# Moving half of a probability exchange to GpSimd, an accumulating transfer behind it, and reordering turns and products between attention steps

## The chip, the cores and the metric

The kernel runs on one core of a Trainium2 chip (trn2). A NeuronCore has a matrix engine (TensorE, PE in the profile), a vector engine (VectorE, DVE), a scalar engine (ScalarE, ACT), GpSimd (POOL) and a queue engine that only issues transfers here (SyncE, SP). The metric is the device time of one execution in microseconds (us), the median of several executions.

## The reference, cut to what matters

Eight batches of 512 tokens with 512 features. Each goes through a layer norm, causal cross-attention with 16 heads of 32, a residual, a second layer norm, a low-rank feed-forward network, and a residual:

```python
def _L0_xattn_ref(q, k, v, Wq, bq, Wk, bk, Wv, bv, Wo, bo):
    qh = _split_heads(q @ Wq.T + bq); kh = _split_heads(k @ Wk.T + bk); vh = _split_heads(v @ Wv.T + bv)
    scores = einsum('bhqd,bhkd->bhqk', qh, kh) / sqrt(32)
    attn = softmax(where(causal, scores, -inf))
    return merge_heads(attn @ vh) @ Wo.T + bo

x = x + _L0_xattn_ref(layernorm(x), ctx, ctx, Wq, bq, Wk, bk, Wv, bv, Wo, bo)
# ffn: gelu((x @ U1) @ V1 + b1) @ U2 @ V2 + b2
x = x + _L0_ffn_ref(layernorm(x), U1, V1, b1, U2, V2, b2)
```

All is float32. The kernel keeps that precision by splitting each operand into a rounded high part and a low part, and by making three products (high by high, high by low, low by high) of each pair.

## The kernel before, in words

The kernel is one program in two phases. The attention phase takes up the first 770 us of the profiled span, the feed-forward phase the rest; only the attention phase is touched by the change.

**Slots.** A batch has 4 groups g of 4 heads, a group has 3 units u of query and key tiles: u = 0 is the last query tile against all 512 keys, u = 1 the third tile against 384 keys, u = 2 the two first tiles (256 and 128 keys). So a batch has 12 slots (g, u). In each slot TensorE makes the scores into PSUM (`scores`), VectorE adds the causal mask and takes row minima (`minima`, line 729), and ScalarE makes the exponentials and their sums (`exps`, line 591). TensorE can begin the scores of the next slot only when all exponentials of this one are done (`pe.wait_ge(exp_done, n * HG)`), as both use the same four PSUM banks.

**Turning and weighing.** Probabilities must be turned (keys onto partitions) before they weigh the values. Those of u = 2 are turned on TensorE (`turn`, line 988). Those of u = 0 and u = 1 are turned in 32 x 32 blocks on VectorE (`turn_blocks`, line 720, from `probs_wide` into `halfway`), and the blocks then change places over partitions by transfers from `halfway` to `turned`: the exchange. It is 16 transfers for each of the two units, all 16 pairs (i, j) of 32-partition quarters, listed in `PAIRS`. Each is 64 KB for u = 0 and 48 KB for u = 1. `BY_POOL = (4, 5)` says how many of the 16 GpSimd issues (line 523); SyncE issues the others (line 420). TensorE weighs a group with `weigh` (lines 1003, 1008) one group later: u = 0 in the first slot of the next group, right behind that slot's scores, and u = 2 and u = 1 in its second slot. `weigh` waits for all 16 transfers of its unit.

**Work between.** Between its scores and the next slot TensorE does other work, in an order that `made_in(kind, g)` writes out by hand: the products (`product`, line 892) and the turns of tokens (`tokens`, line 917) that prepare the next batch and finish the last one. Keys are ("c", t), ("x", t): turn of a tile of the context or of the normalised tokens, four transposes; ("q", n), ("k", n), ("v", t): projections, 12 matmuls; ("o", t): output projection of the batch before, 12 matmuls. `pieces` cuts this list into halves of slots by the weights `SHARES`, with a transpose counted 1 and a matmul of a product 2. A batch is of kind "first", "mid" (six of the eight) or "last".

**The ring.** All this work, the turned probabilities ("t", slot, j) and the spread denominators ("m", g) go through a ring of three PSUM banks. A bank is claimed in the order in which banks were given back by TensorE, and TensorE waits (`claim`) until ScalarE or VectorE has emptied it. Turned tokens are emptied by ScalarE (high part, line 574) and then VectorE (low part, line 705); an "o" tile by VectorE alone, which adds the residual (`out_tile`, line 741); q, k and v by ScalarE. The "m" bank is claimed behind the first piece that ends in the first half of u = 1. ScalarE and VectorE empty a half's banks at fixed places of their own order: VectorE behind the minima of the slot (first half) and behind the turning (second half).

**Queues.** SyncE's order in a group is: exchange 0, exchange 1; in group 0 the load of the next tokens (`xbuf`) ahead of exchange 0 and the load of the next context between the two; in group 1 the stores of the finished batch; in group 2 a broadcast of 1 MB into `xres`. GpSimd's order is: spread the reciprocals (line 514), exchange 0, in group 3 an accumulating transfer of 1 MB that adds x to `xres` (line 538, `accum_op=ALU.add`), `attn_lo` (line 518), exchange 1. The result of the accumulating transfer is read by `out_tile`, in group 1 of the next batch or in the tail. VectorE's order in u = 1 of group 0: minima, first half, scaling of the attention output (line 785), turning, second half, statistics of two token tiles of the next batch (`tile_stats`, line 694).

Of the kernel before, what the change touches and what calls it, by code (L numbers as in the profile page):

```python
# [8 lines left out]
ALU = mybir.AluOpType  # L9
# [4 lines left out]
P = 128  # L14
# [65 lines left out]
def attention_phase(nc, kept, x, ctx_in, Wq, bq, Wk, bk, Wv, bv, Wo, bo, x1_dram, U1, V1, b1, U2, V2, b2):  # L80
# [3 lines left out]
    with ExitStack() as ctx:  # L84
# [33 lines left out]
        xres = kept.xres  # L118
# [46 lines left out]
        x_loaded = sem("x_loaded")  # L165
# [42 lines left out]
        TURNS = 3  # L208

        PAIRS = [(i, (i + d) % Q) for d in range(Q) for i in (0, 2, 1, 3)]  # L210
        BY_POOL = (4, 5)

        def blocks(j):

# [6 lines left out]
        def made_in(kind, g):  # L221


            if g == 0:
                if kind == "first":
                    return keys("V") + [("K", 1), ("Q", 1)] + keys("w")
                return [("q", 2), ("k", 2), ("q", 3), ("k", 3)]
            if g == 1:
                if kind == "first":
                    return [("q", 2), ("k", 2), ("bo", 0), ("q", 3), ("k", 3)] + keys("c")  # L230
                if kind == "last":
                    return keys("o")
                return [("o", 0), ("c", 0), ("o", 1), ("c", 1), ("o", 2), ("c", 2), ("c", 3), ("o", 3)]
            if kind == "last":
                return [("d", g * UNITS + u) for u in range(UNITS)]
            if g == 2:
                return [("v", 0), ("x", 0), ("x", 1), ("v", 1), ("x", 2), ("x", 3), ("k", 0), ("q", 0)]
            return [("q", 1), ("k", 1), ("v", 2), ("v", 3)]

        def matmuls(key):  # L240
            return 4 if key[0] in "cxw" else 15 if key[0] == "d" else NK * len(TERMS)
# [239 lines left out]
        @block.gpsimd  # L481
        def _(pool):
            pool.memset(ident[:, :], 0.0).then_inc(const_step, 1)
            pool.wait_ge(const_step, 1)
            pool.affine_select(out=ident[:, :], in_=ident[:, :], compare_op=ALU.not_equal, fill=1.0,
                               base=0, pattern=[[-1, P]], channel_multiplier=1).then_inc(ident_made, 1)
            pool.memset(minus_half[:, :], -0.5).then_inc(const_step, 1)
            pool.memset(causal_add[:, :], 0.0).then_inc(const_step, 1)
            pool.memset(ones_row[:, :], 1.0).then_inc(const_step, 1)
            pool.wait_ge(const_step, CONSTS)  # L490
            pool.affine_select(out=causal_add[:, 3 * P:S], in_=causal_add[:, 3 * P:S], compare_op=ALU.is_ge, fill=-MASKED,
                               base=0, pattern=[[-1, P]], channel_multiplier=1).then_inc(const_step, 1)

            def rstds(done, means=True):

                wait_apart(pool, const_step, CONSTS, mv_done, done * NT + NT)
                if means:
                    if done:
                        pool.wait_ge(normed, done * NT)
                    pool.tensor_scalar(mean_neg[:, :], mv[:, :, 0], -1.0, None, ALU.mult).then_inc(mean_negated, 1)  # L500
                pool.tensor_scalar(varp[:, :], mv[:, :, 1], EPS, None, ALU.add).then_inc(var_done, 1)
                pool.wait_ge(var_done, done + 1)
                pool.tensor_tensor(rstd[:, :], varp[:, :], minus_half[:, :], ALU.pow).then_inc(rstd_done, 1)
                if means:
                    pool.wait_ge(rstd_done, done + 1)
                    pool.wait_ge(mean_negated, done + 1)
                    pool.tensor_tensor(mean_scaled[:, :], mean_neg[:, :], rstd[:, :], ALU.mult).then_inc(mean_done, 1)

            def spread_rden(n):

                if not (isinstance(n, int) and n == 1):
                    wait_apart(pool, const_step, CONSTS, attn_ready, n - 1)
                wait_apart(pool, const_step, CONSTS, recip_done, n)
                pool.tensor_copy(rden_rep, rden[:, :, :].rearrange("p h t -> p t h").unsqueeze(3).to_broadcast([P, NT, HG, HD])).then_inc(rden_spread, 1)  # L514

            def attn_lo(grp, g):
                pool.wait_ge(attn_rounded, grp + 1)
                pool.tensor_tensor(attnT[:, 1, g, :], attn[:, :], attnT[:, 0, g, :].bitcast(FP32), ALU.subtract).then_inc(attn_ready, 1)

            def exchange(grp, u):  # L520
                exchange_ready(pool, grp, u)
                for i, j in PAIRS[-BY_POOL[u]:]:
                    pool.dma_start(arrived(u, i, j), turned_block(u, i, j)).then_inc(exchanged_pool[u], 16)  # L523

            rstds(0)

            def step(b, kind, odd=None):
                for g in range(NG):
                    grp = b * NG + g
                    begun = not (kind == "first" and g == 0)  # L530
                    if begun:
                        spread_rden(grp)
                    if g == 1 and kind != "last":
                        rstds(b + 1)
                    exchange(grp, 0)
                    if g == 3:
                        pool.wait_ge(xres_set, b * 16 + 16)
                        pool.dma_start(xres[:, :, :], x[bass.ds(b, 1), :, :].rearrange("a (t p) d -> p (a t) d", p=P),
                                       accum_op=ALU.add).then_inc(residual_ready, 16)
                    if begun and g != 1:  # L540
                        attn_lo(grp - 1, (g - 1) % NG)
                    exchange(grp, 1)
                    if begun and g == 1:
                        attn_lo(grp - 1, 0)

            unrolled(step)
            rstds(B, False)

# [132 lines left out]
        def _(dve):  # L681
# [11 lines left out]
            def tile_stats(t):  # L693
                nc.vector.bn_stats(stats[:, t, :], xbuf[:, t, :]).then_inc(stats_done, 1)
# [48 lines left out]
            def reciprocals(n):  # L743

                dve.wait_ge(exp_done, n * UNITS * HG)
                if n > 1:
                    dve.wait_ge(rden_spread, n - 1)
                nc.vector.reciprocal(rden[:, :, :], den[:, (n - 1) % 2, :, :]).then_inc(recip_done, 1)  # L748
# [16 lines left out]
            def step(b, kind, odd=None):  # L765
# [11 lines left out]
                for slot in range(SLOTS):  # L777
# [10 lines left out]
                        turned_out(b, kind, slot, banks - 1)  # L788
                    if u == 0 and begun:
                        reciprocals(grp)  # L790
                    if u < 2:
                        turn_blocks(b, g, u)
                    empty(g, u, 1)
                    if kind == "first" and slot == 1:
                        for k in range(NK):
                            dve.wait_ge(bv_rounded, k + 1)
                            nc.vector.tensor_scalar(bv_rep[:, 1, k, :], bv_rep[:, 0, k, :].bitcast(FP32), bvc[:, k:k + 1], -1.0,
                                                    ALU.subtract, ALU.mult).then_inc(bv_split, 1)
                    if g == 0 and kind != "last" and u:
                        if u == 1:  # L800
                            dve.wait_ge(x_loaded, b * 16 + 32)
                        tile_stats(2 * u - 2)
                        tile_stats(2 * u - 1)
                    if g == 0 and kind != "last" and u == 2:
                        mean_and_variance(b + 1)
                    if kind == "last" and slot > FF_SLOT:
# [644 lines left out]
```

## Time and profile before

| | |
|---|---|
| median of 3 runs | 1033.38 us (1033.35 to 1037.36) |
| profiled execution, own time | 1031.01 us |
| its span | 1029.2 us |
| PE busy | 922.8 us (90%) |
| DVE busy | 692.2 us (67%) |
| ACT busy | 642.7 us (62%) |
| POOL busy | 249.3 us (24%) |
| granted TensorE clock, mean | 0.978 |

The busy shares say which engine has least slack, but not what a slot waits for. For that the reader takes the timeline of TensorE: the start of each `score_ps` group marks a slot, and a bracket at the end of a row tells how long the engine sat idle before it and what released it. "issue" there is time for which the view shows no releaser.

### The profile page before, as it was taken

The numbers are of one execution on the slowest core, as the hardware profiler recorded it, in microseconds if no ns is written. First come the engines' busy times: TensorE is split into PE (matmuls) and PEld (weight loads), VectorE is DVE, ScalarE is ACT, GpSimd is POOL, SyncE is SP. The second block draws the span as 40 slices with busy tenths as digits, with TensorE's granted clock in tenths as the row PEclk, the third lists the DMA queues.
The fourth block names the chain that finished last, engine by engine and source line by source line (L and its number), as shares of the span: only waits on it lengthen the run. The fifth ranks groups of instructions, "written<-read, shape, count | busy, mean of one in ns | idle before, by whom it ended". The sixth has DMA issues, their size and how long they took to land. (4 is left out here: it accounts for less than half of the span.)

```text
span 1029.2 us, 20498 instructions
## 1 busy us (share of the span) xinstructions
PE 922.8 (90%) x7205; PEld 702.6 (68%) x7205; DVE 692.2 (67%) x1880; ACT 642.7 (62%) x1683; POOL 249.3 (24%) x424
## 2 busy tenths in 40 slices
PE   5998899889989898998989898896579999999998
PEld 5776676667667676666766676675467777877776
DVE  5667668667657876765876677576735766676654
ACT  4567566656655765665666566565416667767665
POOL 1122323333233232323324232333301011100000
PEclk9999999999999999999999999999889999999999
DMA  8243764565466556456546645575826347654446
GB/s 286 56 117 73 156 166 114 132 170 142 123 152 159 139 129 164 131 138 167 143 127 148 167 126 123 120 195 149 180 72 164 109 117 144 164 132 114 103 94 131
DMA packets 90922, 142.43 MB, mean 138 GB/s; under 512 B 22466, under 2 KB 34242, under 8 KB 90692
## 3 DMA queue, kind: packets, MB, share of 16 engines
q1 hardware_dynamic: 73156, 108.08, 39.1%
q0 software_dynamic: 17664, 33.05, 16.0%
q8 instruction: 57, 0.93, 0.4%
q14 instruction: 45, 0.37, 0.1%
HBM read 65.55 MB, written 16.78 MB: 80 GB/s over the span
## 5 line engine op out<-in xcount | busy, mean ns | idle before, releaser
L729 DVE CUSTOM_DVE_ANT_0 score_ps<-score_ps,causal_add 128x128 f32<-128x128 f32 (+3 forms) x512 | 232.8, 522 | 90.2 <-PE score_ps L981 90.2
L591 ACT ACTIVATE probs_wide<-score_ps,shift 128x512 f32<-128x512 f32 (+1 forms) x256 | 160.0, 644 | 81.2 <-DVE shift L729 81.2
L523 POOL DMA_DIRECT2D turned<-halfway x288 | 143.8, 516 | 113.6 <-DVE halfway L720 99.7
L720 DVE STREAM_TRANSPOSE halfway<-probs_wide 128x512 f32<-128x512 f32 (+1 forms) x256 | 140.4, 604 | 0.3 <-ACT probs_wide L591 0.3
L591 ACT ACTIVATE probs_last<-score_ps,shift 128x256 f32<-128x256 f32 (+1 forms) x256 | 104.3, 428 | 51.7 <-DVE shift L729 51.7
L1282 DVE TENSOR_TENSOR hT<-gelu,hT 128x512 fp32r<-128x512 f32 x128 | 88.0, 690 | 70.0 <-ACT hT L1269 69.7
L1262 ACT ACTIVATE gelu<-psf,b1c 128x512 f32<-128x512 f32 x128 | 88.1, 688 | 49.0 <-PE psf L1403 45.3
L981 PE MATMUL score_ps<-k,q 32*128 32x512 f32 (+3 forms) x1024 | 97.5, 473 | 23.0 <-ACT probs_wide L591 14.8
L892 PE MATMUL ring<-xnT,wqT 128*128 128x512 f32 x384 | 105.6, 412 | 6.2 <-DVE xnT L705 6.2
L1412 PE MATMUL psf<-hT,wkT 128*128 128x512 f32 x384 | 108.7, 399 | 2.3 <-DVE hT L1282 1.8
L1403 PE MATMUL psf<-pT,wqT 128*128 128x512 f32 x384 | 109.5, 401 | 0.0
L892 PE MATMUL ring<-wvT,cxT 128*128 128x512 f32 x384 | 96.1, 400 | 9.7 <-DVE xnT L705 9.7
L579 ACT ACTIVATE turned<-ring 128x512 f32<-128x512 f32 x64 | 35.4, 596 | 102.6 <-PE ring L988 102.4
L1003 PE MATMUL out_ps<-turned,vc 128*32 128x128 f32 x1792 | 67.1, 292 | 35.7 <-issue 21.9
L892 PE MATMUL ring<-cxT,wkT 128*128 128x512 f32 x384 | 95.4, 397 | 0.0
L892 PE MATMUL ring<-woT,attnT 128*128 128x512 f32 x348 | 89.6, 403 | 6.4 <-DVE xres L741 6.4
L1003 PEld LDWEIGHTS out_ps<-turned,vc 128*32 128x32 f32 x1792 | 52.3, 117 | 61.1 <-issue 58.3
L892 PEld LDWEIGHTS ring<-wvT,cxT 128*128 128x128 f32 x384 | 69.8, 188 | 27.0 <-DVE xnT L705 11.3
L1412 PEld LDWEIGHTS psf<-hT,wkT 128*128 128x128 f32 x384 | 71.1, 188 | 24.0 <-DVE hT L1282 7.7
L892 PEld LDWEIGHTS ring<-xnT,wqT 128*128 128x128 f32 x384 | 70.3, 193 | 24.9 <-DVE xnT L705 9.0
L514 POOL COPY attn<-rden 128x512 f32<-128x512 f32 x31 | 18.9, 609 | 271.2 <-DVE rden L748 271.2
L981 PEld LDWEIGHTS score_ps<-k,q 32*128 32x128 f32 x1024 | 43.4, 184 | 59.0 <-ACT probs_wide L591 35.6
(127 smaller groups left out, 1481.4 us busy)
## 6 DMA issues: line engine op xcount, KB each, us to landing
turned<-halfway SPq DMA_DIRECT2D x384, 64.0 KB, 2.4
turned<-halfway SPq DMA_DIRECT2D x352, 48.0 KB, 2.0
xbuf<-in_x_dram SPq DMA_DIRECT2D x8, 1024.0 KB, 5.5
vc<-in_ctx_dram SPq DMA_DIRECT2D x8, 1024.0 KB, 6.7
turned<-halfway POOLq DMA_DIRECT2D x128, 64.0 KB, 2.3
xres<-x_scratch SPq DMA_DIRECT2D x8, 1024.0 KB, 8.3
xres<-in_x_dram POOLq DMA_DIRECT2D x8, 1024.0 KB, 9.9
x_scratch<-xres SPq DMA_DIRECT2D x32, 256.0 KB, 2.6
```

What stands on the lines that cost most here:

```text
L523: pool.dma_start(arrived(u, i, j), turned_block(u, i, j)).then_inc(exchanged_pool[u], 16)
L579: nc.scalar.activation(turned_last[:, j, :], bank(kind, ("t", slot, j))[:, :], ACT.Copy).then_inc(leaves(kind, ("t", slot, j)), 1)
L591: done = nc.scalar.activation(probs[u][:, h, c0:c1], score_ps[:, h, c0:c1], ACT.Exp, scale=-1.0, bias=shift[:, par, h, i:i + 1], accum_out ...
L720: nc.vector.transpose(halfway[u][:, :, h, :, :].rearrange("p j k c -> p k j c"), probs[u][:, h, 0:(NT - u) * P].rearrange("p (k j c) -> p ...
L729: done = nc.vector.tensor_tensor_reduce(out=score_ps[:, h, c0:c1], in0=score_ps[:, h, c0:c1], in1=causal_add[:, S - (c1 - c0):S], scale=1. ...
L892: done = nc.tensor.matmul(ps[:, :], terms[n][0], terms[n][1], start=(n == 0 and key[0] != "bo"), stop=(n == len(terms) - 1))
L981: done = nc.tensor.matmul(score_ps[:, h, c0:c1], q4[rows, g, qt * P:(qt + 1) * P], k4[rows, g, 0:c1 - c0], start=True, stop=True)
L1003: done = nc.tensor.matmul(out.rearrange("p (i c) -> p i c", i=Q), values, turned[u][:, :, h, kt, :], start=(kt == 0), stop=(kt == qt))
L1262: nc.scalar.activation(gelu[:, m % RING, :], h_ps[m % BANKS][:, :], ACT.Gelu_apprx_tanh, bias=b1c[:, m:m + 1]).then_inc(gelu_done, 1)
L1282: return nc.vector.tensor_tensor(out, whole, hi_half.bitcast(FP32), ALU.subtract)
L1403: done = nc.tensor.matmul(h_ps[m % BANKS][:, :], v1[:, i, m * P:(m + 1) * P], pT[:, j % 2, i2, :], start=(n == 0), stop=(n == 2))
L1412: done = nc.tensor.matmul(q_ps[:, :], u2[:, w, n, :], hT[:, n % RING, a, :], start=(n == 0 and i == 0), stop=(n == NF - 1 and i == 2))
```

## The change

Four edits. GpSimd issues 9 and 8 of the 16 transfers of the two units, in place of 4 and 5. The accumulating transfer of group 3 goes behind GpSimd's share of exchange 1 and behind `attn_lo`. The written order of turns and products alternates in groups 1 (kind "mid"), 2 and 3; q0 moves from the end of group 2 to the start of group 3, and v2 from group 3 to group 2. VectorE takes the token statistics in group 0 ahead of the turning.

```diff
-        BY_POOL = (4, 5)
+        BY_POOL = (9, 8)
...
-                return [("o", 0), ("c", 0), ("o", 1), ("c", 1), ("o", 2), ("c", 2), ("c", 3), ("o", 3)]
+                return [("c", 0), ("o", 0), ("c", 1), ("o", 1), ("c", 2), ("o", 2), ("c", 3), ("o", 3)]
...
             if g == 2:
-                return [("v", 0), ("x", 0), ("x", 1), ("v", 1), ("x", 2), ("x", 3), ("k", 0), ("q", 0)]
-            return [("q", 1), ("k", 1), ("v", 2), ("v", 3)]
+                return [("v", 0), ("x", 0), ("v", 1), ("x", 1), ("v", 2), ("x", 2), ("k", 0), ("x", 3)]
+            return [("q", 0), ("v", 3), ("q", 1), ("k", 1)]
...
                     exchange(grp, 0)
-                    if g == 3:
-                        pool.wait_ge(xres_set, b * 16 + 16)
-                        pool.dma_start(xres[:, :, :], x[bass.ds(b, 1), :, :].rearrange("a (t p) d -> p (a t) d", p=P),
-                                       accum_op=ALU.add).then_inc(residual_ready, 16)
                     if begun and g != 1:
                         attn_lo(grp - 1, (g - 1) % NG)
                     exchange(grp, 1)
                     if begun and g == 1:
                         attn_lo(grp - 1, 0)
+                    if g == 3:
+                        pool.wait_ge(xres_set, b * 16 + 16)
+                        pool.dma_start(xres[:, :, :], x[bass.ds(b, 1), :, :].rearrange("a (t p) d -> p (a t) d", p=P),
+                                       accum_op=ALU.add).then_inc(residual_ready, 16)
...
                     if u == 0 and begun:
                         reciprocals(grp)
+                    if g == 0 and kind != "last" and u:
+                        if u == 1:
+                            dve.wait_ge(x_loaded, b * 16 + 32)
+                        tile_stats(2 * u - 2)
+                        tile_stats(2 * u - 1)
                     if u < 2:
                         turn_blocks(b, g, u)
                     empty(g, u, 1)
...
-                    if g == 0 and kind != "last" and u:
-                        if u == 1:
-                            dve.wait_ge(x_loaded, b * 16 + 32)
-                        tile_stats(2 * u - 2)
-                        tile_stats(2 * u - 1)
```

## Rows read from the trace of the kernel before

**Rows 1.** Waits of TensorE, 60 to 700 us: total us, times, longest us.

```profile
PE out_ps L1003 <- issue: 20.0, 7, 3.4
PE ring L892 <- DVE xnT L705: 15.9, 14, 1.4
PE ring L892 <- DVE xres L741: 6.4, 6, 1.1
PE score_ps L981 <- ACT probs_last L591: 3.9, 6, 0.7
```

**Rows 2.** Timeline of TensorE across a batch's start: start us, us, work, idle before.

```profile
477.00 1.14 PE L981 MATMUL score_ps<-k,q 32*128 32x512 f32 x8
480.76 1.56 PE L1003 MATMUL out_ps<-turned,vc 128*32 128x128 f32 x32 [2.62 <-issue]
...
487.58 0.93 PE L981 MATMUL score_ps<-k,q 32*128 32x384 f32 x8
```

**Rows 3.** Windows: stretch, length, busy us by engine, granted clock, DMA share, GB/s.

```profile
483.00:485.00 2.00, 2.00 (x10) 1.82 (x9) 0.00 (x0) 1.34 (x3) 0.00 (x0) 0.59 0.37 87
```

**Rows 4.** Transfers issued in 471:473 us, then the page's medians: KB, us to landing.

```profile
turned<-halfway SPq DMA_DIRECT2D x3, 64.0 KB, 6.4
...
turned<-halfway SPq DMA_DIRECT2D x384, 64.0 KB, 2.4
...
xres<-in_x_dram POOLq DMA_DIRECT2D x8, 1024.0 KB, 9.9
```

**Rows 5.** Timeline of the two issuing queues, 395 to 510 us.

```profile
401.20 7.49 SPq L420 DMA_DIRECT2D turned<-halfway  x12
...
466.42 17.76 SPq L420 DMA_DIRECT2D turned<-halfway  x23
...
468.77 1.42 POOL L538 DMA_DIRECT2D xres<-in_x_dram  x1
```

**Rows 6.** GpSimd's exchange transfers: ns min/median/max of an issue.

```profile
L523 POOL DMA_DIRECT2D turned<-halfway x288: 496/498/1066, 40.5 to 738.8; - x144
```

**Rows 7.** Timeline of TensorE, starts of the slots of groups 1 to 3.

```profile
412.52 1.14 PE L981 MATMUL score_ps<-k,q 32*128 32x512 f32 x8 [0.67 <-ACT probs_last L591]
...
419.11 0.93 PE L981 MATMUL score_ps<-k,q 32*128 32x384 f32 x8 [0.19 <-ACT probs_wide L591]
...
425.80 0.94 PE L981 MATMUL score_ps<-k,q 32*128 32x256 f32 x16
426.67 3.02 PE L892 MATMUL ring<-woT,attnT 128*128 128x512 f32 x12
...
434.62 1.14 PE L981 MATMUL score_ps<-k,q 32*128 32x512 f32 x8
...
441.20 0.93 PE L981 MATMUL score_ps<-k,q 32*128 32x384 f32 x8 [0.18 <-ACT probs_wide L591]
...
449.37 0.94 PE L981 MATMUL score_ps<-k,q 32*128 32x256 f32 x16
...
457.93 1.14 PE L981 MATMUL score_ps<-k,q 32*128 32x512 f32 x8
```

**Rows 8.** Timeline of VectorE and ScalarE in groups 0 and 1.

```profile
406.59 1.24 DVE L694 BATCH_NORM_STATS2 stats<-xbuf 128x6 f32<-128x512 f32 x2
...
421.14 0.65 DVE L741 TENSOR_TENSOR xres<-ring,xres 128x512 f32<-128x512 f32 x1
...
423.21 0.59 DVE L729 CUSTOM_DVE_ANT_0 score_ps<-score_ps,causal_add 128x384 f32<-128x384 f32 x1
...
423.55 0.60 ACT L574 ACTIVATE cxT<-ring 128x512 fp32r<-128x512 f32 x1
```

**Rows 9.** Timeline of TensorE in the tail of the attention phase.

```profile
748.92 1.94 PE L1003 MATMUL out_ps<-turned,vc 128*32 128x128 f32 x32 [11.72 <-DMA turned<-halfway]
...
755.73 0.86 PE L1003 MATMUL out_ps<-turned,vc 128*32 128x128 f32 x24 [2.11 <-DMA turned<-halfway]
```

**Rows 10.** Timeline of SyncE's queue in the tail.

```profile
730.62 23.73 SPq L420 DMA_DIRECT2D turned<-halfway  x23
```

## The prediction

> **What bounds the kernel now.** I read the page's busy shares first (PE 90%, no other engine over 67%), then the waits of TensorE, then its timeline slot by slot, and last the two issuing queues. The waits [rows 1] show four kinds of stall in the attention phase: seven waits of `weigh` (2.9 us each, 20.0 in all), fourteen of a product for a ring bank or an xnT part (15.9), six of an "o" product for a bank (6.4), and six of the scores for exponentials behind the slot with statistics (3.9). The timeline puts each at a fixed place of the batch, so a term below is "so much per batch, so many batches". For a slot I write T for its start, and all slots run from scores to scores.
>
> The seven are the first slot of a batch. In [rows 2] it goes from 477.00 to 487.58, 10.58 us. The same slot of a group without the stall is 441.20 - 434.62 = 6.58 [rows 7]. Of the 4.00 between, 2.62 is idle and about 1.38 is work at a lower clock: the granted clock right behind the idle is 0.59, the 1.2 GHz level [rows 3]. What `weigh` waits for is exchange 0 of group 3. In another group SyncE issues its 12 transfers in 7.49 us, 0.62 each, and one lands in 2.4 [rows 4, 5], so about 10 us. In group 3 the 23 of both exchanges take 17.76, 0.77 each, and those issued in 471:473 land in 6.4. The accumulating megabyte is issued at 468.77, in the midst of exchange 0, and lands in 9.9 [rows 4, 5].
>
> **Part 1: accumulating transfer behind exchange 1, and the new shares.** SyncE's share of exchange 0 becomes 7 x 0.62 = 4.3 us, GpSimd's 9 x 0.50 = 4.5 [rows 5, 6]. From 466.4 exchange 0 has landed at about 466.4 + 4.5 + 2.4 = 473.3, and `weigh` wants it at 477.0 + 1.1 = 478.1. The stall goes with 4.8 us to spare, and even the 12 transfers of before would make it (476.3) without the accumulation. In groups 0 to 2 nothing waited for the exchange, so there the new shares gain nothing. GpSimd's `attn_lo` then starts up to 2.5 us later if its input is there, which nothing on TensorE's path waits for; the accumulation used to stand there for 1.42. SyncE's loads and stores that follow come some 4 us earlier.
> What is late next: exchange 1 of group 3. Its share on GpSimd starts behind `attn_lo` and ends near 477, the accumulation is issued at 477 to 478.5 and lands near 488. The second slot's `weigh` wants exchange 1 at T + 8.1 = 485.1, and by 479.5 it has landed. The accumulation now lies beside the load of the next tokens; its reader comes a group later. Gain: 4.00 x 7 = 28.0. Bounds: 0 if the delay only moves to exchange 1, and 28.0 + 7 x (3.4 - 2.62) = 33.5 if each wait were like the longest [rows 1]. I take 28.0, from the row.
>
> The Trainium skill (DMA: Bandwidth & Descriptors, Issuing engines are not separate DMA queues) says that transfers issued by several engines interleave on the same DMA engines, so that spreading them saves only issue time. The 6.4 against 2.4 us [rows 4] agrees: another queue's megabyte delays SyncE's transfers. By that rule the new shares alone would bring nothing in steady state, which is my term for groups 0 to 2 as well.
>
> **Part 2: group 2 and 3 order, seven batches.** v1 claimed the bank of x0, whose low part VectorE writes only behind the minima; now v1 follows x0 at once and claims the bank of v0, long empty. The second slot of group 2, 449.37 - 441.20 = 8.17, then holds the same work as that of group 1 (scores, two weighings, two token turns, "m", 12 matmuls), 425.80 - 419.11 = 6.69 [rows 7]: gain 1.48. The third slot, 457.93 - 449.37 = 8.56, had x2, x3, k0 and then q0, which waits for all of xnT; now v2, x2, k0, x3. That is the content of group 1's third slot, 434.62 - 425.80 = 8.82 less its stall 6.4/6 = 1.07 [rows 1], 7.75: gain 0.81. q0 now starts about 2.9 us behind x3, and x3 costs ScalarE 0.60 and VectorE 0.65 [rows 8] by T + 1.7: no wait. Group 1's second slot has as many exponentials and turns and starts without waiting, so they fit. Sum 2.29 x 7 = 16.0; bounds 0 (ScalarE or VectorE take over) and 15.9 + 1, the stalls of [rows 1] and what their ends cost.
>
> **Part 3: group 1 order, six batches.** Here alternating hurts, as I follow the ring. First slot: c0 comes first, so ScalarE has its high part (0.60, [rows 8]) between exponentials 0, 1 and 2, 3. That slot ends with the exponentials (TensorE already waits 0.19, [rows 7]), so 6.59 becomes about 7.15: +0.55. Second slot: o0 ends there, then "m" and c1, then o1, which claims the bank of o0. VectorE empties o0 only behind the slot's minima. These end at 423.80, T + 4.7 [rows 7, 8], in the new order at about T + 4.55; with `out_tile` (0.65) o1 can start at T + 5.2, where TensorE is ready at T + 3.5. Then 12 matmuls, 3.0 [rows 7] with an overlap at the end: the slot takes 8.15 in place of 6.69: +1.5. Third slot: o3 claimed the bank of o2; now it claims that of c2, emptied at about T + 4.8 where TensorE comes at T + 4.9. The 1.07 goes: 7.75. Net +1.0 per batch, 6 x 1.0 = 6.0 lost. Bounds: a gain of 6.4, if only the old stall goes, and a loss of 12.3, if only the two new ones come.
>
> **Part 4: statistics ahead of turning.** Two tiles are 1.24 us [rows 8]. VectorE has both ahead of the next minima in either order, so those start at the same time and the 0.65 wait for exponentials (3.9 / 6, [rows 1]) stays. Behind them exchange 1 of group 0 starts 1.24 later, covered: it is wanted some 20 us on. In u = 2 there is no turning. Cost 0; without that cover 1.24 x 7 = 8.7, and at best 3.9 gained.
>
> **Part 5: tail.** The last group's exchange is waited for with nothing beside it: 11.72 and 2.11 us [rows 9]. SyncE's 23 issues take 23.73 us there, 1.03 each [rows 10], as they queue behind loads for the next phase. With 15 in place of 23, 8 x 1.03 = 8.2 are saved if the rate stays. At the other end both waits go whole, 13.8, since the loads ahead of the exchange come earlier and the rate comes near 0.62. If only exchange 0's five fewer issues count, 5.2. I take 9, nearest the first. The accumulation follows GpSimd's 17 issues from 730.6 on, so it is issued by about 741 of the old time and lands near 751. `out_tile` wants it behind 48 matmuls of 3.0/12 that follow the second wait, 755.7 - 9 + 12 = 759: a margin of 8.
>
> **Sum.** 28.0 + 16.0 - 6.0 + 0 + 9 = 47.0. Against the profiled execution's own 1031.0 that gives 984.0; the median of the runs is 2.4 above it, so 986.4, and I say 986. The feed-forward phase is untouched.
>
> **Rivals.**
> A. The batch-start stall only moves. The accumulation and the token load, two megabytes, now run together with exchange 1 of group 3, and the second slot waits for that. For it: landings go from 2.4 to 6.4 beside one megabyte [rows 4]. Against: exchange 1 is issued ahead of both and has 5 us. Price: the 28 gone, 1014.
> B. ScalarE or VectorE become the bound where TensorE's stalls go: x1's and x3's low parts now stand between VectorE's turning and the next minima, 0.65 each. Price: the 16 of part 2 gone, 1002.
> C. Group 1 costs nothing or gains: 986 - 6 = 980, or 974 with the whole 6.4.
> D. Slower: GpSimd's issue is stretched. Place: its 9 issues of exchange 0. There are 11.7 us from the end of turning (466.4) to `weigh` (478.1), less 2.4 to land: it decides from 9.3 / 9 = 1.03 us an issue, in 28 groups. At 1.3 it costs 28 x (11.7 + 2.4 - 11.7) = 67 us against 47 gained: 1053. For it: the longest issue of before is 1.066; against: the median is 0.498 and the minimum 0.496, beside a VectorE that is 67% busy [rows 6].
> E. Nothing moves, as another stall takes each place in turn: 1033.
>
> To D belongs a rule of the Trainium skill (SBUF — State Buffer, 🔬 SBUF: two separate sides): VectorE instructions in a two-port mode lock GpSimd out of the port by which it writes descriptors, so such transfers are issued late. The trace doesn't bear this out, by the row just given; by the rule alone this change would come out as D.
>
> **How the numbers follow.** Chances: forecast 0.65, A 0.12, B 0.09, C 0.07, D 0.05, E 0.02. Range 974 to 1012: C's end below, nearly to A's above, with the bounds of parts 3 and 5 (about 7 each way) inside. Under 0.5% (5 us) this kernel can't be told from no change. Faster 0.92 (forecast, A, B, C, less 0.01), same 0.03 (E and that), slower 0.05 (D).
>
> **What would show it.** In the changed profile: the first slot of a batch 6.6 us, with no `weigh` wait and no clock of 0.6 behind it (part 1); the second and third slots of group 2 at 6.7 and 7.75; group 1's three at 7.15, 8.15 and 7.75, with a wait of an "o" product for `xres` line 741 now in the second slot, 1.7 us; the wait for `probs_last` unchanged at 0.65; the tail's two waits shortened by 9 together. GpSimd's issue median at 0.50. The forecast is wrong if `weigh` still waits at batch starts, or if the scores wait for exponentials in group 2 by more than 0.3.

## The result, and the profile after

The changed kernel takes 974.05 us (median of 4 runs, 969.83 to 975.31) against 1033.41 (1033.35 to 1037.36), ratio 0.941 with a 95% interval of 0.937 to 0.945. The forecast was 986: right in direction and in most of its mechanism, but 12 us short of a change of 59. The median of 974.05 stands at the very lower end of the range of 974 to 1012, and by the ratio (0.941 of 1033.4 is 972.4) the change went beyond it.

The profiled execution of after has a span of 973.5 us, 55.7 less than before. The waits of TensorE in the attention phase, in the view and window of [rows 1]:

```profile
PE score_ps L981 <- ACT probs_wide L591: 17.4, 32, 1.9
PE score_ps L981 <- ACT probs_last L591: 7.4, 7, 3.5
PE ring L892 <- DVE xres L741: 7.0, 6, 1.2
PE out_ps L1003 <- DMA turned<-halfway: 3.0, 2, 1.9
```

Two rows of [rows 1] are gone: the seven waits of `weigh` at batch starts and the fourteen of products for `xnT` line 705. The six waits for `xres` line 741 are still there, 1.2 us each where they were 1.1, but at another place. The waits for `probs_wide` grew from 8.4 us to 17.4. Most of that is the view's: in after the window to 700 us takes in four waits of the last batch, 1.00 to 1.9 us each, which stand behind 700 us in before. Part is group 1, whose second slot now begins behind a wait of 0.62 where it was 0.19. The timeline of TensorE in after, to be held against [rows 2] and [rows 7]; first group 1 and group 2 of a mid batch, then the start of the next:

```profile
388.92 1.14 PE L981 MATMUL score_ps<-k,q 32*128 32x512 f32 x8 [0.68 <-ACT probs_last L591]
...
396.00 0.93 PE L981 MATMUL score_ps<-k,q 32*128 32x384 f32 x8 [0.62 <-ACT probs_wide L591]
...
398.87 0.60 PE L856 MATMUL ring<-ident,attn 128*128 128x128 f32 x4
399.31 0.60 PE L917 MATMUL ring<-ident,vc 128*128 128x128 f32 x4
401.08 3.03 PE L892 MATMUL ring<-woT,attnT 128*128 128x512 f32 x12 [1.18 <-DVE xres L741]
404.04 0.94 PE L981 MATMUL score_ps<-k,q 32*128 32x256 f32 x16
...
408.16 0.60 PE L917 MATMUL ring<-ident,vc 128*128 128x128 f32 x4
408.98 3.02 PE L892 MATMUL ring<-woT,attnT 128*128 128x512 f32 x12 [0.22 <-DVE cxT L705]
411.92 1.14 PE L981 MATMUL score_ps<-k,q 32*128 32x512 f32 x8
...
418.52 0.93 PE L981 MATMUL score_ps<-k,q 32*128 32x384 f32 x8 [0.19 <-ACT probs_wide L591]
...
425.04 0.94 PE L981 MATMUL score_ps<-k,q 32*128 32x256 f32 x16
...
428.79 0.60 PE L917 MATMUL ring<-ident,xbuf 128*128 128x128 f32 x4
429.14 2.99 PE L892 MATMUL ring<-cxT,wkT 128*128 128x512 f32 x12
431.97 0.60 PE L917 MATMUL ring<-ident,xbuf 128*128 128x128 f32 x4
...
451.60 1.14 PE L981 MATMUL score_ps<-k,q 32*128 32x512 f32 x8
452.67 1.08 PE L1003 MATMUL out_ps<-turned,vc 128*32 128x128 f32 x32
...
458.19 0.93 PE L981 MATMUL score_ps<-k,q 32*128 32x384 f32 x8 [0.43 <-ACT probs_wide L591]
```

At the batch start `weigh` follows the scores at once (452.67 behind 451.60) and takes 1.08 where it took 1.56 in [rows 2]; the slot is 458.19 - 451.60 = 6.59 against 10.58. Group 1 shows the loss that the prediction worked out: "m" and a token turn behind o0, and o1 waiting 1.18 for the bank that VectorE empties at line 741. The tail, against [rows 9]:

```profile
693.52 1.08 PE L1003 MATMUL out_ps<-turned,vc 128*32 128x128 f32 x32 [1.12 <-DMA turned<-halfway]
695.01 1.53 PE L988 MATMUL ring<-ident,probs_last 128*128 128x128 f32 x12 [0.41 <-ACT probs_last L591]
698.44 0.86 PE L1003 MATMUL out_ps<-turned,vc 128*32 128x128 f32 x24 [1.89 <-DMA turned<-halfway]
699.23 5.96 PE L962 MATMUL score_ps<-woT,attnT 128*128 128x512 f32 x18
```

Adding up all slots of both traces, from scores to scores, gives where the 55.7 came from. The lengths are read from the timeline of TensorE over the whole attention phase; the rows above show one of each kind.

| place | before, us | after, us | gained | predicted |
|---|---|---|---|---|
| first slots of batches 1 to 7 | 74.8 | 46.2 | 28.6 | 28.0 |
| group 2, second slots (7) | 57.2 | 45.7 | 11.5 | 10.4 |
| group 2, third slots (7) | 59.8 | 52.2 | 7.6 | 5.7 |
| group 1 of six mid batches | 132.4 | 138.1 | -5.7 | -6.0 |
| first slot of group 2, last batch | 8.6 | 6.6 | 2.0 | 0 |
| from the last slot's scores to the end | 295.5 | 284.6 | 10.9 | 9 |
| all other slots | | | 0.8 | 0 |
| sum | | | 55.7 | 47.0 |

The feed-forward phase is the same in both: 258.4 us from its first transposes to the end (770.80 and 715.07 to the ends of the spans).

### The profile page after: what moved, and what is told of

Its sections match the earlier page's. It is cut to its first block and busy times, and to the rows that moved or that the text cites. A ratio compares the mean times of both kernels' runs of the same rounds, so it can differ in the third digit from the quotient of the medians.

```text
span 973.5 us, 20498 instructions
## 1 busy us (share of the span) xinstructions
PE 910.6 (94%) x7205; PEld 694.7 (71%) x7205; DVE 689.3 (71%) x1880; ACT 642.2 (66%) x1683; POOL 374.5 (38%) x680
## 5 line engine op out<-in xcount | busy, mean ns | idle before, releaser
L523 POOL DMA_DIRECT2D turned<-halfway x544 | 268.1, 503 | 100.3 <-DVE halfway L720 82.4
L1262 ACT ACTIVATE gelu<-psf,b1c 128x512 f32<-128x512 f32 x128 | 88.3, 690 | 48.8 <-PE psf L1403 45.1
L892 PE MATMUL ring<-wvT,cxT 128*128 128x512 f32 x384 | 98.1, 402 | 0.0
L981 PEld LDWEIGHTS score_ps<-k,q 32*128 32x128 f32 x1024 | 43.1, 183 | 59.5 <-ACT probs_wide L591 36.9
L1234 POOL DMA_DIRECT2D y<-x_scratch x8 | 10.7, 1332 | 194.6 <-DMA y<-in_L_ffn_b_dram 194.6
L892 PEld LDWEIGHTS ring<-cxT,wkT 128*128 128x128 f32 x384 | 70.9, 188 | 14.4 <-issue 0.2
L1403 PEld LDWEIGHTS psf<-pT,wqT 128*128 128x128 f32 x384 | 69.9, 188 | 15.0 <-DVE pT L1282 0.2
L892 PEld LDWEIGHTS ring<-wvT,cxT 128*128 128x128 f32 x384 | 69.2, 188 | 15.6 <-issue 1.3
## 6 DMA issues: line engine op xcount, KB each, us to landing
xres<-in_x_dram POOLq DMA_DIRECT2D x8, 1024.0 KB, 12.2
```

Of the source, the lines that this page charges most:

```text
L892: done = nc.tensor.matmul(ps[:, :], terms[n][0], terms[n][1], start=(n == 0 and key[0] != "bo"), stop=(n == len(terms) - 1))
L981: done = nc.tensor.matmul(score_ps[:, h, c0:c1], q4[rows, g, qt * P:(qt + 1) * P], k4[rows, g, 0:c1 - c0], start=True, stop=True)
L1262: nc.scalar.activation(gelu[:, m % RING, :], h_ps[m % BANKS][:, :], ACT.Gelu_apprx_tanh, bias=b1c[:, m:m + 1]).then_inc(gelu_done, 1)
L1403: done = nc.tensor.matmul(h_ps[m % BANKS][:, :], v1[:, i, m * P:(m + 1) * P], pT[:, j % 2, i2, :], start=(n == 0), stop=(n == 2))
```

## Experiments

All were timed against the kernel before on the same chip; its 25 runs over the four sessions go from 1028.6 to 1037.4, median 1033.5. "Changed kernel" is the kernel after, 974.05.

**The two edits of the exchange, each undone and each alone.** acc_back undoes the move of the accumulation, old_shares the shares; only_acc and only_shares make one of the two edits in the kernel before.

```diff
# acc_back, on the changed kernel
                     exchange(grp, 0)
+                    if g == 3:
+                        pool.wait_ge(xres_set, b * 16 + 16)
+                        pool.dma_start(xres[:, :, :], x[bass.ds(b, 1), :, :].rearrange("a (t p) d -> p (a t) d", p=P),
+                                       accum_op=ALU.add).then_inc(residual_ready, 16)
...
-                    if g == 3:
-                        pool.wait_ge(xres_set, b * 16 + 16)
-                        pool.dma_start(xres[:, :, :], x[bass.ds(b, 1), :, :].rearrange("a (t p) d -> p (a t) d", p=P),
-                                       accum_op=ALU.add).then_inc(residual_ready, 16)
# old_shares, on the changed kernel
-        BY_POOL = (9, 8)
+        BY_POOL = (4, 5)
```

> The changed kernel with the accumulating transfer back in its old place, between GpSimd's shares of exchange 0 and exchange 1 of group 3; the shares stay 9 and 8. Theory 1 (the stall came of the accumulation colliding with exchange 0 while SyncE still issued its 12 transfers): now all 16 transfers of exchange 0 are issued within 4.5 us, so the accumulation meets exchange 1 alone, which has until the second slot. First slots of a batch stay at 6.6 us, no wait of weigh over 0.5; the tail is 0 to 4 us longer; 974 to 979 us. Theory 2 (the place of the accumulation decides by itself, whoever issues the exchange): seven first slots go back to about 10.6, so 974 + 28 = 1002 us.

> The changed kernel with the shares 4 and 5 again; the accumulation stays behind exchange 1. Theory 1: the 12 transfers of SyncE take 7.5 us without the accumulation, exchange 0 has landed by 476.3 of the old time against 478.1 wanted, so first slots stay at 6.6. Exchange 1 (11 issues of SyncE behind) is now nearer its limit, at most 1 us of wait in each second slot. The tail loses 4 to 8 us, and the group 1 to 2 wait of the last batch (2 us, behind the feed-forward loads) comes back: 980 to 991 us. Theory 3 (the shares removed the stall, the accumulation's place did not): 974 + 28 = 1002 us or more.

> The kernel before with one edit: the accumulation behind exchange 1. Theory 1: the seven first slots lose their 4.1 us each, 28.6 in all, the tail gains little (0 to 4): 1001 to 1006 us. Theory 3 (shares): stays at 1033 within 5.

> The kernel before with one edit: GpSimd issues 9 and 8. Theory 1 says that this alone also removes the stall of the first slots, as exchange 0 is issued before the accumulation starts: 28.6 for the slots, 2 for the last batch's group 1, 5 to 11 for the tail: 992 to 998 us. Theory 2 (place of the accumulation): only the tail and the last batch gain, 1020 to 1026 us.

| | accumulation in its old place | accumulation behind exchange 1 |
|---|---|---|
| shares 4 and 5 | 1033.4 (before) | only_acc 1012.6, ratio 0.978 (0.974 to 0.982) |
| shares 9 and 8 | only_shares 993.8, ratio 0.961 (0.957 to 0.964) | - |

and with the other edits in: acc_back 980.1 (0.948, 0.945 to 0.951), old_shares 1006.4 (0.974, 0.970 to 0.978), against 974.05 with both.

Theory 2 falls: acc_back's first slots are all 6.6 and it lost 6 us, not 28; only_shares removed the stall by itself. Theory 3 falls too: with the old shares and the accumulation moved, the first slots are 6.6 as well. Either edit removes the stall of the first slot. But old_shares and only_acc were 15 and 7 us slower than the upper ends of my expectations (acc_back 1 us), and their traces show why. TensorE in only_acc at a batch start, then SyncE and GpSimd there:

```profile
466.18 1.14 PE L981 MATMUL score_ps<-k,q 32*128 32x512 f32 x8
...
472.76 0.93 PE L981 MATMUL score_ps<-k,q 32*128 32x384 f32 x8 [0.43 <-ACT probs_wide L591]
...
476.59 0.86 PE L1003 MATMUL out_ps<-turned,vc 128*32 128x128 f32 x24 [2.11 <-DMA turned<-halfway]
...
482.61 0.94 PE L981 MATMUL score_ps<-k,q 32*128 32x256 f32 x16
```

```profile
455.57 18.05 SPq L420 DMA_DIRECT2D turned<-halfway  x23
...
464.69 1.42 POOL L543 DMA_DIRECT2D xres<-in_x_dram  x1
```

The first slot is clean, and the second one waits 2.11 for exchange 1 and takes 482.61 - 472.76 = 9.85 us, where after has 5.95, in part at the lower clock. That is rival A, the stall that moves, in part: this slot is the longest of the eight of its kind. The eight take 59.5 us in only_acc, 48.8 in before and 47.8 in after, so 10.7 of the 28.6 gained in the first slots came back, and another 3.6 in the tail; the third slots of group 0 gave 2.2. The accumulation stands behind GpSimd's share of exchange 1, which ends at 464.7, but SyncE issues its own share until 473.6. So with the old shares it still runs into exchange 1. That it is the accumulation which delays the second slot is shown by tiny_acc below, which has the old shares without the megabyte: there the second slots of group 0 in batches 1 to 7 are all 5.96. The same holds for old_shares, which has 56.3 us in its second slots; but half of what it lost against the changed kernel, 14.1 of 28.0 in the profiled executions, is the tail (298.7 against 284.6). With the new ones SyncE is done when the accumulation is issued. The queues in after, in the same place:

```profile
440.99 10.53 SPq L420 DMA_DIRECT2D turned<-halfway  x15
451.68 0.46 SPq L411 DMA_DIRECT2D xbuf<-in_x_dram  x1
...
452.26 1.42 POOL L543 DMA_DIRECT2D xres<-in_x_dram  x1
```

All of exchange 1 is issued by 452.3, and then the two megabytes go, 8 us ahead of the next exchange.

The Trainium skill (DMA: Bandwidth & Descriptors, Issuing engines are not separate DMA queues) says that more issuing engines save only the time to issue. The runs agree as to what is saved: 18 us of SyncE's issues at a batch start in only_acc against 10.5 in after. But the gain was larger than that saving at any one place: only_shares is 40 us faster than before (37.1 between the profiled executions). Of these 28.6 are the first slots, where what was issued late met the megabyte, 4.2 the tail, and 3.3 the last batch's group 2; the slots of the other groups 1, 2 and 3 didn't change.

**Is it the accumulation's bytes?** tiny_acc is the kernel before with 2 KB accumulated in place of 1 MB; it leaves the residual out of nearly all of the first output.

```diff
-                        pool.dma_start(xres[:, :, :], x[bass.ds(b, 1), :, :].rearrange("a (t p) d -> p (a t) d", p=P),
+                        pool.dma_start(xres[:, 0:1, 0:4], x[bass.ds(b, 1), :, :].rearrange("a (t p) d -> p (a t) d", p=P)[:, 0:1, 0:4],
                                        accum_op=ALU.add).then_inc(residual_ready, 16)
```

> The kernel before with the accumulating transfer cut to 4 columns of one tile (2 KB in place of 1 MB), in its old place; the residual is therefore left out of the first output for all other elements. Theory 1 (its bytes on the DMA engines delay exchange 0, not its issue on GpSimd): the seven first slots fall to 6.6 us, no clock dip, 28.6 us; the tail gains up to 8: 996 to 1004 us. Rival (the issue on GpSimd, or the wait for the broadcast in front of it, holds the exchange): stays above 1025.

1000.5 us, ratio 0.967 (0.965 to 0.970). The first slots fall to 6.6 with the shares and the order as before. GpSimd still issues the transfer at the same place, though in 0.97 us and not 1.42, and this comes behind its own share of exchange 0. So it was the megabyte's traffic. The tail did not gain, against my expectation:

```profile
716.46 1.94 PE L1003 MATMUL out_ps<-turned,vc 128*32 128x128 f32 x32 [11.37 <-DMA turned<-halfway]
```

```profile
694.13 5.12 SPq L474 DMA_DIRECT2D vc<-x_scratch  x4
699.30 0.78 SPq L475 DMA_DIRECT2D b1c<-in_L_ffn_b_dram  x1
700.18 21.72 SPq L420 DMA_DIRECT2D turned<-halfway  x23
```

11.37 us of waiting without the accumulation against 11.72 with it [rows 9]: in the tail exchange 0 waits for SyncE's issues, which stand behind two megabytes (the broadcast into `xres` and the four loads of `vc`) and the b1 load. There the shares are what counts: in only_shares this wait is 1.62. The accumulation's place counts for exchange 1 of the tail: in acc_back the second `weigh` waits 7.30 us (7.44 in only_shares), in after 1.89. That is the 6 us of acc_back, whose tail is 6.5 longer.

**The order of the turns and products.** g23_old takes the order of groups 2 and 3 from before, g1_old that of group 1; g1_new is a third order.

```diff
# g1_new, on the changed kernel; g1_old and g23_old have the lists of before
-                return [("c", 0), ("o", 0), ("c", 1), ("o", 1), ("c", 2), ("o", 2), ("c", 3), ("o", 3)]
+                return [("o", 0), ("c", 0), ("o", 1), ("c", 1), ("o", 2), ("c", 2), ("o", 3), ("c", 3)]
```

> The changed kernel with the written order of groups 2 and 3 as before. The prediction's part 2 said 16.0 us for these edits; the slots of the changed trace say 7 x (1.64 + 1.09) = 19.1. Theory S (slots add up): 974 + 19 = 993 us, 990 to 996. Theory C (part of the gain of the whole is a better granted clock, not slots): more than 996.

> The changed kernel with group 1 of a mid batch in its old order. Ring theory (the new order makes o1 wait for the bank of o0 in the second slot and puts a token turn's high part between exponentials in the first): group 1's slots go from 7.08, 8.02, 7.91 back to 6.59, 6.69, 8.8, so 6 x 0.93 = 5.6 us faster, 968 us. Rival (alternating pays everywhere, as the slots of group 2): slower by 0 to 6, 974 to 980.

> The changed kernel with a third order in group 1: o0 c0 o1 c1 o2 c2 o3 c3. By the ring, o3 then claims the bank of c1, long empty, and o1 that of o0, a whole turn and a slot border behind it. Ring theory: slots of 6.59, 6.69 and 7.5, 20.8 us in place of 23.0, so 6 x 2.2 = 13 us faster than the changed kernel: 961 us (958 to 964). Rival (ScalarE or VectorE bound the third slot, since c3's halves stand at its end): the third slot stays near 7.9 or the first slot of group 2 grows by 0.5 or more: 964 to 968.

g23_old 992.1 (0.962, 0.959 to 0.964), 18 us more: theory S. Its slots of group 2 are 19.2 longer, its tail 1.9 shorter. g1_old 966.6 (0.937, 0.935 to 0.940), 7 us less: the alternation of group 1 was a loss, 5.6 in the slots of group 1. g1_new 959.1 (0.929, 0.927 to 0.932), 15 less than the changed kernel, 13 expected: 13.6 in the slots of group 1, and a tail 1.9 shorter. TensorE in group 1 of g1_new:

```profile
382.03 1.14 PE L981 MATMUL score_ps<-k,q 32*128 32x512 f32 x8 [0.64 <-ACT probs_last L591]
...
388.62 0.93 PE L981 MATMUL score_ps<-k,q 32*128 32x384 f32 x8 [0.20 <-ACT probs_wide L591]
...
395.32 0.94 PE L981 MATMUL score_ps<-k,q 32*128 32x256 f32 x16
396.18 3.02 PE L892 MATMUL ring<-woT,attnT 128*128 128x512 f32 x12
399.04 0.60 PE L917 MATMUL ring<-ident,vc 128*128 128x128 f32 x4
399.39 3.01 PE L892 MATMUL ring<-woT,attnT 128*128 128x512 f32 x12
402.25 0.60 PE L917 MATMUL ring<-ident,vc 128*128 128x128 f32 x4
402.77 1.14 PE L981 MATMUL score_ps<-k,q 32*128 32x512 f32 x8
...
685.26 4.39 PE L962 MATMUL score_ps<-woT,attnT 128*128 128x512 f32 x18
```

Three slots of 6.59, 6.70 and 7.45, without a bracket on any product. The last row is the tail, behind a wait of 1.64 us for the exchange: 18 matmuls in 4.39 us, where after takes 5.96 behind a wait of 1.89. The granted clock was 1.00 from 685 to 688 us here, and 0.64 from 699 to 702 in after. That is 1.6 of the 1.9 by which the tails differ. It is not the order in group 1: best_stats_u2 below has the same order and takes 6.00. What brings the clock down in one tail and not in another stays open.

**The statistics.** stats_back puts them behind the turning again in the changed kernel; old_shares_stats_back does so with the old shares; best_stats_u2 is g1_new with all four tiles behind the minima of u = 2.

```diff
# best_stats_u2, on g1_new
-                    if g == 0 and kind != "last" and u:
-                        if u == 1:
-                            dve.wait_ge(x_loaded, b * 16 + 32)
-                        tile_stats(2 * u - 2)
-                        tile_stats(2 * u - 1)
...
+                    if g == 0 and kind != "last" and u == 2:
+                        dve.wait_ge(x_loaded, b * 16 + 32)
+                        for t in range(NT):
+                            tile_stats(t)
                     if g == 0 and kind != "last" and u == 2:
                         mean_and_variance(b + 1)
```

> The changed kernel with the statistics behind the turning again. Theory: VectorE does the same work ahead of the next minima, 0 within 1 us, 974. Rival: exchange 1 of group 0 starts 1.24 us earlier and something waits for it, or the wait for the load of x used to be hidden: 3 to 9 us either way.

> The changed kernel with the shares 4 and 5 and with the statistics behind the turning. With the old shares alone it took 1006 us, and there VectorE waited for the load of x ahead of the statistics (2.44 us at 470.66 to 473.10), so the turning and the next minima stood behind that wait. Theory L (the statistics' place costs something only where the load is late): the exchange and the minima still wait for the statistics, but turning is ahead of the load's wait; the wait of TensorE for probs_last in the third slot goes from up to 2.45 back towards 0.65, 999 to 1004 us. Rival (the second slot's weigh wait is all of the loss of the old shares): no change, 1006 within 2.

> The kernel with the third order of group 1 (959 us) and with all four statistics behind the minima of u = 2 in group 0, none in u = 1. VectorE sits idle 2.06 us ahead of the next slot's minima there, and the two tiles more take 1.24. So the next minima don't move and those of u = 2 start 1.24 us earlier: the third slot of group 0 goes from 7.28 to 6.55, 0.7 x 7 = 5 us: 954 us (953 to 956). Rival (VectorE then comes late for the next slot, or GpSimd's rstds do): no gain, 959.

stats_back 973.2 (0.943, 0.940 to 0.946): nothing, as predicted. old_shares_stats_back 1001.4 (0.966, 0.961 to 0.971), 5 less than old_shares. Where the load is late, VectorE of old_shares shows the cost of a wait set ahead of the turning:

```profile
473.10 1.29 DVE L694 BATCH_NORM_STATS2 stats<-xbuf 128x6 f32<-128x512 f32 x2 [2.44 <-DMA xbuf<-in_x_dram]
```

In the changed kernel this wait doesn't occur, but for the very first load. With the statistics back behind the turning the waits of VectorE for this load fall from 9.3 us, six waits, to 0.6, one wait (the first load left out), and the third slots of group 0 are 9.0 us shorter in sum, as theory L says. But its second slots are 4.9 longer (9.5 us at two batch starts where old_shares has 6.6 and 6.8), and the two profiled executions differ by 0.6 only. So the third slots bear the theory out, and the 5 us between the medians are not shown to be its worth.

best_stats_u2 956.0 us (0.9245, 0.922 to 0.927), 3 less than g1_new where 5 were expected. The third slot of group 0 went from 7.28 to 6.54, as the theory says, but in six batches and not in seven, 4.3 us: in batch 0 it stays at 11.0, and the slot behind it grows from 7.03 to 7.74. The tail was 2.0 us longer than in g1_new: the same 18 matmuls took 6.00 us where they took 4.39 there, and the wait ahead of them 2.02 for 1.64. VectorE in the third slot, all four tiles ahead of the next minima, with 1.31 to spare:

```profile
456.49 2.47 DVE L694 BATCH_NORM_STATS2 stats<-xbuf 128x6 f32<-128x512 f32 x4
...
460.55 0.70 DVE L729 CUSTOM_DVE_ANT_0 score_ps<-score_ps,causal_add 128x512 f32<-128x512 f32 x1 [1.31 <-PE score_ps L980]
```

**The small load ahead of the last exchange.** best_b1_late moves it on SyncE's queue.

```diff
-                        sp.dma_start(kept.b1c[:, :], b1.rearrange("(m p) -> p m", p=P), allow_slow_non_contiguous=True).then_inc(ff_small_loaded, 16)
...
             unrolled(step)
+            sp.dma_start(kept.b1c[:, :], b1.rearrange("(m p) -> p m", p=P), allow_slow_non_contiguous=True).then_inc(ff_small_loaded, 16)
             store_x1(B - 1, lambda t: (tail_left, t + 1))
```

> The same kernel with the load of b1 (8 KB in 2048 packets of 4 bytes) moved on SyncE's queue from group 2 of the last batch to behind the last exchange. Theory: those packets and the two megabytes ahead delay the last exchange (waits of 1.1 and 1.9 us of weigh in the tail); without the small packets 1 to 3 us less than best_stats_u2. Rival: the tail waits for the last exponentials and the end of the exchange anyway, 0; or the end of the phase waits for the late load (about 10 us to land), slower by up to 3.

957.9 us (0.926, 0.924 to 0.929), 2 more than best_stats_u2. The theory fell: the first `weigh` of the tail waits 0.66 instead of 0.91, but the turns 0.88 for the last exponentials instead of 0.64, and the second `weigh` 2.69 instead of 2.02. With the new shares this load does not decide; what it cost with the old ones no run shows.

## Why the prediction was right and where it was wrong

The sum said 47.0 us and the profiled executions differ by 55.7. Three steps of it failed. The largest is the price of part 2: I took the new slots of group 2 to be those of group 1 less the bracket of their stall, 2.29 us a batch, and 2.73 came, 3.1 us over seven batches. The second is "in groups 0 to 2 nothing waited for the exchange": one `weigh` did, 2.0 us. The third is the tail, 9 for 10.9. On top of them, 3.7 us came from carrying a profiled execution over to a median. The parts in turn:

**Part 1, batch starts: right, for a reason that was incomplete.** 28.6 for 28.0. The step "even the 12 transfers of before would make it" held for exchange 0. What it left out is that SyncE's share of exchange 1 would then have met the accumulation: only_acc shows rival A. The new shares are what keeps rival A from happening, so the sentence that they gain nothing was right for groups 0 to 2 of the first seven batches alone. Rivals D and E are out: GpSimd's issue stayed at 0.496 us in the median and 0.767 at most over 544 transfers.

```profile
L523 POOL DMA_DIRECT2D turned<-halfway x544: 496/496/767, 40.6 to 696.2; - x182
```

But the nine issues of exchange 0 take more than 9 x 0.50 where GpSimd pauses ahead of one of them, as it does at this batch start:

```profile
441.39 3.91 POOL L523 DMA_DIRECT2D turned<-halfway  x8 [2.00 <-DVE halfway L720]
446.59 0.50 POOL L523 DMA_DIRECT2D turned<-halfway  x1 [1.29 <-issue]
```

That is 5.7 us and not 4.5, so exchange 0 had some 3 us to spare and not 4.8. There were 16 such pauses, 11.6 us in all, against 10 of 7.1 us in before with 288 issues. No run shows what makes them; the first slots did not wait for them. The Trainium skill (SBUF — State Buffer, 🔬 SBUF: two separate sides) says that a lock held by VectorE keeps GpSimd from writing descriptors. No issue was above the 1.066 of [rows 6], and the pauses were no more frequent than before, so the loss that it would have brought by rival D did not come.

**Part 2, groups 2 and 3: right mechanism, a term too small.** 2.29 a batch was forecast, 2.73 measured, 3.1 us over seven batches: 1.64 and not 1.48 in the second slot, 1.09 and not 0.81 in the third. The second slot of group 1, by which I priced that of group 2, takes 6.69 in before where the same work takes 6.53 in group 2 of after. And the bracket that I took off its third slot is less than the stall there cost. A bracket counts idle from the end of the row before, but without a stall a product starts ahead of that end: in after k0 starts 0.35 behind the start of a turn that is 0.60 long. The cost of a stall is therefore read from start to start. Group 2 of before, in the timeline of TensorE:

```profile
444.44 0.60 PE L917 MATMUL ring<-ident,xbuf 128*128 128x128 f32 x4
446.42 3.02 PE L892 MATMUL ring<-wvT,cxT 128*128 128x512 f32 x12 [1.38 <-DVE xnT L705]
...
451.08 3.02 PE L892 MATMUL ring<-cxT,wkT 128*128 128x512 f32 x12
454.99 3.01 PE L892 MATMUL ring<-xnT,wqT 128*128 128x512 f32 x12 [0.89 <-DVE xnT L705]
```

From the turn to v1 it is 1.98, against 0.35 in after: the stall cost 1.63, not 1.38. From k0 to q0 it is 3.91, against 2.83 from k0 to the next row in after: 1.08, not 0.89. Together 2.71 a batch, 19.0 over seven, and 19.1 were gained. My upper bound, 15.9 + 1, allowed 1 us for what the brackets leave out; it is 3.

**Part 3, group 1: right mechanism, the third slot by luck.** The three slots were forecast as 7.15, 8.15, 7.75 and are 7.08, 8.02 and 7.9; -5.7 for -6.0. The wait for line 741 is in the second slot as said, 1.2 and not 1.7 long. In the third slot two errors nearly cancel: the same work without a stall takes 7.45 (g1_new), 0.3 less than I said, and o3 kept a wait for c2's bank that I had put at zero. Its bracket is 0.22, and from the turn to o3 it is 0.82 in place of 0.35. g1_old confirms it by taking the edit back.

**Part 4, statistics: right** in the changed kernel, 0 in stats_back. In old_shares the place of the statistics did cost something, but not by the lost cover of exchange 1 that the prediction named: VectorE waited there for the load of x, with the turning behind it.

**Part 5, tail: mechanism right, size 9 for 10.9.** SyncE's queue was the bound. The view of [rows 10] in after:

```profile
685.35 11.69 SPq L420 DMA_DIRECT2D turned<-halfway  x15
```

The 15 issues take 11.7 us in place of 23.7: 12 saved, not 8.2, since the rate went from 1.03 to 0.78 us. Of the 13.83 of waits for the exchange 3.01 are left, and 18 matmuls behind them ran longer than before (5.96 against 4.42 us), which took back 1.5. They ran at a lower clock: 0.64 granted from 699 to 702 us, against 1.00 from 756 to 759 in before. The sum missed one more place of the same kind: in the last batch group 1's exchange stands behind the loads for the feed-forward phase, and `weigh` waited there too. The timeline of TensorE in before shows it:

```profile
700.65 1.08 PE L1003 MATMUL out_ps<-turned,vc 128*32 128x128 f32 x32 [1.92 <-issue]
```

The seven waits of [rows 1] are the seven batch starts, but the view that I took ends at 700 us, and this eighth stands at 698.7 to 700.65. The step that failed is "in groups 0 to 2 nothing waited for the exchange", which I had read off the mid batches. It was worth 2.0: this slot is 8.57 in before and 6.59 both in after and in only_shares, so the shares removed it.

**From the profile to the median.** I carried over the 2.4 us by which before's median stood above its profiled execution. In after the profiled execution is 1.3 above the median. So 3.7 of the 12 us are the spread of single executions, which reaches 5 us from the median; that is chance and no term of the kernel. The other 8.7 are the terms above: 3.1 in group 2, 2.0 in the last batch, 1.9 in the tail, 0.6, 0.3 and 0.8 elsewhere, all of one sign. The range's lower end was set at rival C, a single edit gone better, and had no room for four terms that err together.

**Which version to keep.** best_stats_u2, 956.0 us: 7.5% less than before and 18 us less than the changed kernel.

## What to carry to other kernels

An exchange that is issued piece by piece can be delayed by whatever starts before its last piece; put the large transfer behind the last issue of every queue that serves the exchange, and check the end of the other engine's share before trusting the order on one queue. With a small ring of buffers, follow for each claim which work had the bank last and where in its own order the emptying engine stands: alternation paid where the bank's last user was a whole slot back (group 2, and group 1 in g1_new) and cost where it was the product just ended (group 1 in the changed kernel). Price a stall from start to start against the same two rows without it, and not by its bracket. A table of waits is to be taken over the whole phase, the odd first and last rounds too, before it becomes the list of what can be gained.

## What the runs showed of the hardware

Two one-megabyte transfers beside each other in after (the load of x on SyncE's queue and the accumulation on GpSimd's) took 6.4 and 12.2 us to land in the median, against 5.5 and 9.9 in before, where they were issued 15.6 us apart. After an idle of 2.11 us in only_acc 12 matmuls of a product took 4.42 us instead of 3.0, and the granted clock was 0.62, the 1.2 GHz level for much of the time, in the three microseconds from 479. Behind the wait of 1.18 in after 12 such matmuls took 3.03. The length of the wait alone does not tell it: in the tail the clock fell behind a wait of 1.89 in after (0.64 from 699 to 702) and was 1.00 behind 1.64 in g1_new and behind 2.11 in before. The window of only_acc:

```profile
479.00:482.00 3.00, 3.00 (x10) 2.37 (x9) 2.66 (x6) 1.44 (x5) 0.00 (x0) 0.62 1.06 262
```

The third number from the end is the granted clock.
